# A recommender tower with fewer split slots and reordered split passes in its second interaction layer

### What is the reference?

```python
def _cin_layer(h, x0, W, b):
    z = jnp.einsum('bhd,bmd->bhmd', h, x0).reshape(bsz, H * M, d)
    out = jnp.einsum('bcd,oc->bod', z, W) + b[None, :, None]
    return jax.nn.relu(out)
out0 = _cin_layer(inputs, inputs, W0, b0)          # 32 x 32 products -> 128 rows
next_hidden, direct0 = out0[:, :half, :], out0[:, half:, :]
direct1 = _cin_layer(next_hidden, inputs, W1, b1)  # 64 x 32 products -> 128 rows
z = jnp.sum(jnp.concatenate([direct0, direct1], axis=1), axis=-1)
...
h = jnp.concatenate([z, dense_ctx], axis=1)
h = jnp.maximum(h @ W_top1 + b_top1, 0.0)
h = jnp.maximum(h @ W_top2 + b_top2, 0.0)
y = h @ W_top3
```

### Which lines change?

In layer 1, slot 0 is split where the tile's number leaves 1 on division by four (16 tiles); in the other 48 it is a plain fp32 product. The counters of the split tiles go up by 4 instead of 2 so that the waits stay constant in the unrolled loop of four. In every split product the first two passes change places, so that the two passes on the high weights stand next to each other.

```diff
 def high_first(t, model):                       # ScalarE
     ...
-    nc.scalar.activation(z1_hi[:, 0, :, :], zv[:, :, :], ACT.Copy).then_inc(hi_first_done, 2)
+    nc.scalar.activation(z1_hi[:, 0, :, :], zv[:, :, :], ACT.Copy).then_inc(hi_first_done, 4)
 ...
-        if mt >= 0:
+        if mt % 4 == 1:
             high_first(t, mt)
 def low_first(t):                               # VectorE
-    dve.wait_ge(hi_first_done, t + 1)
+    dve.wait_ge(hi_first_done, t + 3)
     nc.vector.tensor_tensor(z1_lo[:, 0, :, :], zv[:, :, :], z1_hi[:, 0, :, :].bitcast(F32),
-                            ALU.subtract).then_inc(lo_first_done, 2)
+                            ALU.subtract).then_inc(lo_first_done, 4)
 def mult1(t, mt, g):
-    if kind == "exact" and mt % 2 == 1:
+    if kind == "exact" and mt % 4 == 1:
 ...
-    if mt % 2 == 1:
+    if mt % 4 == 1:
         low_first(t)
-        dve.wait_ge(lo_first_done, t + 1)
+        dve.wait_ge(lo_first_done, t + 3)
 def split(t, model, j, stop):                   # TensorE
     for h in range(2):
-        passes = [(w1_hi, z1_hi), (w1_lo, z1_hi), (w1_hi, z1_lo)]
+        passes = [(w1_lo, z1_hi), (w1_hi, z1_hi), (w1_hi, z1_lo)]
 def first1(t, model):
-    if model % 2 == 1:
-        pe.wait_ge(lo_first_done, t + 1)
+    if model % 4 == 1:
+        pe.wait_ge(lo_first_done, t + 3)
         split(t, model, 0, False)
         return
```

### What did one profiled run look like?

The page is one execution under the profiler, slowest core; times in us unless marked ns, Lnnn a source line. Parts: engine busy times, 40 slices in busy tenths (PEclk is TensorE's granted clock), DMA queues, the critical chain, the costliest instruction groups (busy, mean ns, idle before and its releaser), DMA issues. The chain is left out here.

```text
span 1018.6 us, 17141 instructions
## 1 busy us (share of the span) xinstructions
PE 992.2 (97%) x3665; PEld 690.1 (68%) x3665; DVE 969.6 (95%) x802; ACT 939.7 (92%) x2676; POOL 893.7 (88%) x514
## 2 busy tenths in 40 slices
PE   4799999999999999999999999999999999999998
PEld 2366676677667667667767766766766776776675
DVE  4799999999999999999999999999999999999984
ACT  2589999999999999999999999999999999999985
POOL 5289999999999999999999999999999999998781
PEclk8899999999999999999999999999999999999999
DMA  7978889888889888888987888888888898888530
GB/s 234 377 274 281 282 301 323 285 289 282 276 284 320 319 281 288 262 285 302 324 292 273 300 264 296 309 312 294 273 294 272 294 324 307 275 294 289 190 90 1
DMA packets 101107, 282.98 MB, mean 278 GB/s; under 512 B 16369, under 2 KB 33521, under 8 KB 84578
## 3 DMA queue, kind: packets, MB, share of 16 engines
q1 hardware_dynamic: 96034, 278.55, 78.9%
q0 software_dynamic: 4096, 4.20, 1.6%
q10 hardware_dynamic: 960, 0.03, 0.1%
HBM read 241.31 MB, written 8.39 MB: 245 GB/s over the span
## 5 line engine op out<-in xcount | busy, mean ns | idle before, releaser
L374 POOL TENSOR_TENSOR z_lo<-z,z_hi 128x1024 fp32r<-128x1024 f32 x319 | 759.8, 2407 | 71.4 <-ACT z_hi L461 60.8
L726 PE MATMUL out<-z_hi,w_hi 128*128 128x512 f32 x960 | 393.3, 410 | 2.6 <-POOL z_lo L374 2.3
L726 PE MATMUL out<-z_lo,w_hi 128*128 128x512 f32 x960 | 379.6, 395 | 0.0
L726 PE MATMUL out<-z_hi,w_lo 128*128 128x512 f32 x960 | 379.5, 395 | 0.0
L605 DVE TENSOR_TENSOR z<-s,f 128x2048 f32<-128x2048 f32 x191 | 368.2, 1928 | 1.0
L461 ACT ACTIVATE z_hi<-z 128x2048 fp32r<-128x2048 f32 x191 | 310.8, 1643 | 3.4 <-DVE z L605 1.9
L710 PE MATMUL out<-z,w0x 128*128 128x512 f32 x512 | 235.2, 603 | 11.0 <-issue 6.4
L726 PEld LDWEIGHTS out<-z_hi,w_hi 128*128 128x128 f32 x960 | 180.5, 188 | 61.7 <-issue 14.8
L726 PEld LDWEIGHTS out<-z_hi,w_lo 128*128 128x128 f32 x960 | 180.6, 188 | 48.9 <-issue 7.7
L726 PEld LDWEIGHTS out<-z_lo,w_hi 128*128 128x128 f32 x960 | 180.5, 188 | 43.5
L605 DVE TENSOR_TENSOR zv<-s,f 128x1024 f32<-128x1024 f32 x160 | 196.2, 1227 | 3.6
(11 more groups left out here) (91 smaller groups left out, 463.6 us busy)
## 6 DMA issues: line engine op xcount, KB each, us to landing
s<-x_dram SPq DMA_DIRECT2D x128, 1024.0 KB, 8.1
s<-x_dram SPq DMA_DIRECT2D x128, 512.0 KB, 5.6
hid<-hid SPq DMA_DIRECT2D x126, 256.0 KB, 6.4
x<-x_dram SPq DMA_DIRECT2D x64, 256.0 KB, 3.9
x_dram<-emb SPq DMA_DIRECT2D x64, 128.0 KB, 3.2
x4p<-x_dram SPq DMA_DIRECT2D x124, 64.0 KB, 2.3
z4p<-x_dram SPq DMA_DIRECT2D x124, 64.0 KB, 2.2
emb<-in_tables,idx_now POOLq DMA_INDIRECT x120, 6.2
```

The costliest lines, as they stand in the source:

```text
L374: nc.gpsimd.tensor_tensor(z1_lo[:, s, :, :], z1[:, k, :, :], z1_hi[:, s, :, :].bitcast(F32), ALU.subtract).then_inc(lo_pool_done, 1)
L726: last = nc.tensor.matmul(acc1(model), w[:, j, h, :], z[:, j, h, :], start=(j == 0 and h == 0 and n == 0), stop=(stop and h == 1 and n == 2))
```

### How fast was the old version?

| | |
|---|---|
| median of three runs | 1020.06 us |
| the profiled execution, its own time and span | 1020.47 us, span 1018.6 us |
| TensorE matmul busy | 992.2 us (97%), 3665 records |
| TensorE weight loads busy | 690.1 us (68%), 3665 records |
| VectorE busy | 969.6 us (95%) |
| ScalarE busy | 939.7 us (92%) |
| GpSimd busy | 893.7 us (88%) |
| granted TensorE clock, mean | 0.993 of full speed |

### What was predicted before the run?

TensorE, busy for all of the 200 us, was taken to set the pace. Sixteen tiles at 0.33 us add 5.3 us, counted as 4.5 for last-tile waits, with nothing from the order: 1024.5 us, range 1005 to 1027 us.

### What happened to the run time?

About level: a run takes 0.44% more time than it did.

The kernel after takes 1024.97 us (median of six runs, 1024.56 to 1025.19) beside 1020.63 us for the kernel before: ratio 1.0044, 95% interval 1.0034 to 1.0055. It is slower by 4.3 us.

A forecast was written before the change was run, and what follows sets the result against it.

The forecast's parts named there:

- both outcomes that the prediction named: Whole kernel: slower at 1024.5 us (slower by over 0.2%: chance 0.65), or faster towards 1009 us (over 0.2%: 0.25).
- the sign: Whole kernel: slower by over 0.2%, chance 0.65; within 0.2% had 0.10, faster by over 0.2% had 0.25.
- the size of the loss: Whole kernel: 4.5 us counted, slower by 0.4%.
- the mechanism: TensorE, busy all 200 us, sets the pace; each plain slot 0 lengthens its sequence by 0.33 us; the order gives nothing.
- a load is asked for with every matmul: Split passes on TensorE: each has its own 0.19 us load, none shown as left out, so the new order gives nothing.
- a skipped load worth 15.5 us: TensorE, 928 neighbour pairs: repeated load skipped or free, pass 0.232 towards 0.215 us, giving 1009 us; faster by over 0.2%: 0.25.
- this work lies off the path: VectorE and ScalarE: a subtraction and a copy less in 16 tiles, worth nothing while TensorE stays the longest.
- the sum: Slot 0 on TensorE: sixteen tiles from split to plain, 0.33 us each, 5.3 us more, counted as 4.5 us.
- some of the last tile's share might vanish: Last tile on TensorE: it waits there anyway, so part of the added time may vanish; 4.5 us counted, not 5.3.
- the price of a slot: Slot 0 on TensorE: split, six passes of 0.232 us, 1.39 us; plain 1.72 us; 0.33 us more per changed tile.
- the deduction: End of the kernel: 5.3 us lowered to 4.5 us because TensorE waits at the last tile anyway.

### Why was the prediction right?

The prediction was 1024.5 us, slower; the kernel takes 1024.97 us beside 1020.63 us, ratio 1.0044 (1.0034 to 1.0055). The stated range, 1005 to 1027 us, took in both outcomes that the prediction named, so what was tested is the sign, the size of the loss and the mechanism.

**The main cause.** A plain slot 0 keeps TensorE 0.33 us longer than a split one, and TensorE sets the step. It has no gap in the steady part, before or after: 200.00 us busy in a stretch of 200 us. Slot 0 as a split product is six fp32r passes of 0.232 us, 1.39 us; as a plain fp32 product it is two matmuls of two records each, 0.43 us a record, 1.72 us. The change turned 16 tiles from split to plain. Measured, a step with a plain slot 0 takes 15.19 us and one with a split slot 14.85 us. With only slot 0 changed and the order of passes left as it was, the kernel took 1024.61 us, ratio 1.0039 (1.0025 to 1.0052): that part is the whole loss within the intervals. In the profiled executions the 56 steps from tile 5 to tile 61 take 841.25 us before, 845.92 us with the whole change and 845.93 us with slot 0 alone. With slot 0 plain in all tiles, 32 changed instead of 16, it took 1028.67 us, 7.7 us over the kernel before, and each step 15.19 us.

**The order of the passes gives nothing.** The prediction argued that a load is asked for with every matmul and that nothing in the trace showed a repeated one left out. With the order alone changed the kernel took 1021.0 us beside 1021.0 us (ratio 1.0002, 0.9993 to 1.0011), and the same 56 steps took 841.18 us for 841.25 us. Each of the 960 passes that reuse their neighbour's weights still has a recorded load of 188 ns, and passes stay 0.23 us apart. The way to a faster kernel that the prediction named, a skipped load worth 15.5 us, did not occur. The Trainium skill, "TensorE: Matmul & The Clock Gate", section "Step-by-step: what each phase is for", says that the load is an instruction of its own so that weights can be loaded once and used by several matmuls. In the trace of the kernel after neighbourhood in program order alone does not bring that about, with 3633 loads for 3633 matmul records. No run here left a load out, so what that would give is not shown.

**VectorE and ScalarE were relieved for nothing in the steady part.** They lost 18.1 and 13.7 us of work. VectorE fell from 198.34 to 193.93 us busy of 200, and the difference came back as a wait for TensorE to free layer 0's product buffer (16.3 us between 200 and 800 us). The prediction had said that this work lies off the path as long as TensorE is the longest.

**What the sum left out.** Sixteen times 0.33 us is 5.3 us; the prediction counted 4.5 us because some of the last tile's share might vanish. It gave no working for these 0.8 us, and by its own price that share is only 0.33 us. From the beginning of the step of tile 1 to the end of the span the profiled executions take 958.43 us before (60.17 to 1018.6) and 962.35 us after (60.75 to 1023.1): 3.92 us more, so 1.4 us of the 5.3 us did not come. By the beginnings of the steps that divides so. 14 tiles pay between the beginning of the step of tile 5 (121.95 us before, 122.50 after) and slot 0 of tile 62 (978.07 and 983.27), 856.12 us before and 860.77 us after, +4.65 us, as priced. The other two changed tiles cost nothing. The early one, tile 3, replaced a split step that had been held up to 15.23 us by a wait for GpSimd, and the steps from tile 1 to tile 5 are 0.03 us shorter in all. From slot 0 of tile 62 to the end it is 40.53 us before and 39.83 us after, 0.70 us less although the last tile's slot 0 is dearer: TensorE waits less for GpSimd's remainders there. These are the late waits of its weight loads (in brackets the idle time and its releaser), two in the kernel before and one in the kernel after:

```profile
995.63 0.19 PEld L726 LDWEIGHTS out<-z_hi,w_hi 128*128 128x128 f32 x1 [0.67 <-POOL z_lo L374]
...
997.98 0.19 PEld L726 LDWEIGHTS out<-z_hi,w_hi 128*128 128x128 f32 x1 [1.13 <-POOL z_lo L374]
```

```profile
1002.40 0.19 PEld L726 LDWEIGHTS out<-z_hi,w_lo 128*128 128x128 f32 x1 [0.52 <-POOL z_lo L374]
```

So here, at the end, the relief of VectorE and ScalarE seems to have been worth something. GpSimd's last two remainders wait for ScalarE's rounding, which waits for VectorE's product; in the kernel before VectorE first makes slot 0's remainder (1.22 us at 985.39), in the kernel after it does not. GpSimd's last two remainders, in the kernel before and in the kernel after:

```profile
993.18 4.75 POOL L374 TENSOR_TENSOR z_lo<-z,z_hi 128x1024 fp32r<-128x1024 f32 x2 [0.90 <-ACT z_hi L461]
```

```profile
997.57 4.78 POOL L374 TENSOR_TENSOR z_lo<-z,z_hi 128x1024 fp32r<-128x1024 f32 x2 [0.33 <-ACT z_hi L461]
```

They begin 15.11 us behind slot 0 of tile 62 before and 14.30 us after, 0.81 us earlier. This is read from the two traces; no run took it apart. The prediction expected the waits of TensorE at the last tile to hide part of that tile's 0.33 us; they shrank by more than that.

So 4.65 - 0.70 - 0.03 = 3.92 us, beside 4.3 us between the medians, and the prediction's 4.5 us came as close as it did partly by luck: the price of a slot was right, the deduction was a guess. The spans differ by 4.5 us because the step of tile 1 begins 0.58 us later in the execution of the kernel after. In the five profiled executions it begins between 59.02 and 61.58 us, and what follows does not depend on it: 958.38 us with the order alone changed, 962.32 us with slot 0 alone. The three kernels with fewer split slots begin it later (60.75 to 61.58) than the two others (59.02 and 60.17). One trace of each does not tell whether that is scatter.

**How the profile is read here.** The share of weight loads, 68% before and 67% after, looks like room on TensorE. The Trainium skill, "Perfetto Trace Analysis", section "Identifying the Most-Contended Engine", prefers that share (with the share of peak arithmetic) to matmul busy time when headroom is judged. In this kernel the load share, taken alone, would have misled: the distances from start to start, 0.232 us for a pass and 0.43 us for an fp32 record, add up to the whole step: 92 passes and 20 records in a pair of steps (48 and 42 passes of layer 1, two of layer 0; 16 records of layer 0, four of the plain slot) make 92 x 0.232 + 20 x 0.43 = 29.9 us, and the pair takes 30.05 us. TensorE had no room.

### What carries over to other kernels?

When two engines are near full, find which one has no gap at all before moving work: taking 1.2 us from VectorE for 0.33 us on TensorE, in each of 16 tiles, looks cheap and lost 4.3 us, because TensorE alone set the step. Price the forms of a product by the distance between starts in a row of back-to-back matmuls, not by recorded length or by the count of passes: here six fp32r passes are cheaper than two plain fp32 matmuls. Putting passes with the same weights side by side does not by itself save their loads: look for the second load in the trace before counting on it.

### What was not expected of the hardware?

An fp32 record of 512 columns takes 0.43 us, and two fp32r passes of 512 columns take 0.465 us. The trace shows one load per record in both forms, but between the loads of fp32 records the loader idles (timeline of the kernel before, in brackets the idle time):

```profile
482.96 0.19 PEld L710 LDWEIGHTS out<-z,w0x 128*128 128x128 f32 x1 [0.24 <-issue]
```

In the row of fp32r passes the loader idles for only 0.04 us between loads of 0.19 us: each load starts with the matmul ahead of it, 0.23 us behind the load before. The Trainium skill, "TensorE: Matmul & The Clock Gate", section "Back-to-back issue gap", says that the spacing in a row of load and matmul is set by both; no run here tells the two apart. The 131 ns that it gives for 512 columns is not what these fp32r passes show, which is 233 ns. Whether the load is what keeps a pass at 0.23 us instead of 0.215 us, half an fp32 record, was not tried.
